# Where the silu gate of a Mamba layer is applied: 24 of 32 feature tiles move from the second projection to the first

**Profile.** The page is one execution under the profiler, slowest core; times in us unless marked ns, Lnnn a source line. Parts: engine busy times, 40 slices in busy tenths (PEclk is TensorE's granted clock), DMA queues, the critical chain, the costliest instruction groups (busy, mean ns, idle before and its releaser), DMA issues.

```text
span 4529.2 us, 72698 instructions; the slowest of 8 cores (4509.6 to 4529.2 us)
## 1 busy us (share of the span) xinstructions
PE 4382.2 (97%) x23412; PEld 2063.9 (46%) x23412; DVE 2318.9 (51%) x3493; ACT 1464.3 (32%) x2589; POOL 1629.0 (36%) x1510
## 2 busy tenths in 40 slices
PE   7999999999999999999999789999999999999996
PEld 3444554544444444444444334444444444444442
DVE  0256666766676766667675254433332333233344
ACT  0044545555555555555544121112121211110000
POOL 1023434343434343434333311114442344334455
PEclk9999999999999999999999899999999999999998
DMA  9555555556466465565532978758785777678885
GB/s 163 104 93 108 110 101 107 106 98 110 96 111 112 92 116 104 99 109 103 105 72 65 204 168 202 201 169 240 231 245 159 226 221 231 176 215 277 276 259 188
DMA packets 375710, 698.81 MB, mean 154 GB/s; under 512 B 101256, under 2 KB 220168, under 8 KB 343176
## 3 DMA queue, kind: packets, MB, share of 16 engines
q1 hardware_dynamic: 290520, 399.22, 32.1%
q0 software_dynamic: 20304, 177.49, 25.0%
q10 hardware_dynamic: 64512, 117.47, 7.2%
HBM read 668.08 MB, written 245.37 MB: 202 GB/s over the span
## 4 chain that ended last, share of the span: by engine, by line
PE 53%; DVE 15%; ACT 14%; issue 8%; DMA 3%; POOL 3%; SPq 3%; DVEq 1%; ACTq 1%; POOLq 0%
PE PS L754 36%; PE PS L664 13%; DVE AR L1008 9%; ACT L845 3%; ACT L870 3%; POOL AR L1253 3%; SPq L502 2%; ACT AR L804 2%; ACT AR L868 2%; DVE AR L1051 2%; DVE AR L1048 1%; DVE AR L1039 1%; ACT AR L854 1%; DMA AR<-wu_bf 1%; ACT AR L845 1%
## 5 line engine op out<-in xcount | busy, mean ns | idle before, releaser
L664 PE MATMUL PS<-AR 128*128 128x512 bf16 x10240 | 2258.9, 380 | 27.8 <-DMA AR<-xt 26.8
L754 PE MATMUL PS<-AR 128*128 128x512 bf16 x8192 | 1815.1, 381 | 45.6 <-DVE AR L1074 35.2
L664 PEld LDWEIGHTS PS<-AR 128*128 128x128 bf16 x10240 | 997.4, 98 | 1193.1 <-issue 37.1
L754 PEld LDWEIGHTS PS<-AR 128*128 128x128 bf16 x8192 | 792.4, 98 | 1032.2 <-issue 108.9
L1008 DVE SCALAR_TENSOR_TENSOR AR<-AR 128x256 f32<-128x256 bf16 x1152 | 716.1, 629 | 182.9 <-ACT AR L804 99.2
L1276 POOL TENSOR_TENSOR AR<-AR 128x512 f32<-128x512 f32 x248 | 361.9, 1459 | 1134.0 <-ACT AR L905 1130.6
L1105 DVE TENSOR_TENSOR AR<-PS,AR 128x512 f32<-128x512 f32 x256 | 177.0, 691 | 1043.0 <-PE PS L754 1043.0
L905 ACT ACTIVATE AR<-AR 128x512 f32<-128x512 f32 x256 | 161.3, 630 | 1237.8 <-DVE AR L1105 1230.1
L1253 POOL TENSOR_TENSOR AR<-AR 128x512 f32<-128x512 f32 x128 | 162.1, 1267 | 833.7 <-DVE AR L1051 833.7
L946 DVE CAST AR<-PS 128x512 bf16<-128x512 f32 x320 | 218.1, 681 | 232.6 <-PE PS L664 232.3
L845 ACT ACT_TABLE_LOAD x127 | 162.9, 1283 | 482.5 <-DVE AR L1008 482.5
(11 more groups left out here) (119 smaller groups left out, 2871.9 us busy)
## 6 DMA issues: line engine op xcount, KB each, us to landing
AR<-win_t POOLq DMA_DIRECT2D x80, 1024.0 KB, 11.6
AR<-wu_bf SPq DMA_DIRECT2D x75, 1024.0 KB, 7.5
AR<-wo_bf SPq DMA_DIRECT2D x64, 1024.0 KB, 7.2
wo_bf<-wout_t POOLq DMA_DIRECT2D x32, 1024.0 KB, 17.4
wu_bf<-wup_t POOLq DMA_DIRECT2D x32, 1024.0 KB, 17.4
AR<-xt SPq DMA_DIRECT2D x128, 256.0 KB, 6.1
r_sp<-AR ACTq DMA_DIRECT2D x128, 256.0 KB, 6.2
AR<-r_sp SPq DMA_DIRECT2D x128, 256.0 KB, 6.9
```

The source lines that it names most:

```text
L664: mm = e.matmul(ps[0:128, 0:TT], wtile(i)[:, dc * 128:(dc + 1) * 128], xsl(it, dc), start=(dc == 0), stop=(dc == 31))
L754: mm = e.matmul(ps[0:128, 0:TT], w2(tile_of[G], dc), ysl(tt, dc), start=(dc == 0 and mat == 0), stop=(dc == 31))
```

**Starting point.**

| what | value |
|---|---|
| median of 3 runs | 4534.5 us |
| the profiled execution: its own time, its span | 4531.05 us, 4529.2 us |
| spans of the 8 cores | 4509.6 to 4529.2 us |
| granted TensorE clock, mean, each core | 0.986 to 0.989 |
| TensorE matmul busy | 4382.2 us (97%) |
| VectorE busy | 2318.9 us (51%) |
| ScalarE busy | 1464.3 us (32%) |
| GpSimd busy | 1629.0 us (36%) |

**Task.**

```python
proj = hidden @ in_proj_w.T                  # 2048 x 4096 by 4096 x 10304: gate | hbc | dt
xBC  = silu(causal_conv4(hbc))
y    = ssm_scan(xBC, dt) + x * D             # 64 heads of 64, 8 groups
yn   = rms_norm_per_group(y) * norm_weight   # 2048 x 4096
yn   = yn * silu(gate)
h1   = layernorm(hidden + yn @ out_proj_w.T)
out  = layernorm(h1 + ffn(h1))               # W_up 4096 x 4096, with a rank-8 LoRA of one of 4 experts
```

**Patch.** For gate tiles 0 to 23 ScalarE reads the finished product from PSUM and writes its silu to the buffer that the cast wrote to. A transposed load brings the `yn` tile of the same features and tokens, VectorE multiplies the two and `norm_weight`, and the product is stored to `gate_sp`. For these tiles the second stage loads the finished operand from `gate_sp` straight into `ysl`. Tiles 24 to 31 go the old way. The gate tiles now start one group of the scan later in the order, the second weight tile of the second stage has a buffer of its own and is loaded in the first stage, the small matrix `bstT` is loaded after it, and the scan's temporary `ytmp` has one buffer in place of two.

```diff
-    ytmp = [f32v(O_YTMP + 2048 * i, 512) for i in range(2)]
+    ytmp = f32v(O_YTMP, 512)
+    ybuf = [bfv(O_YTMP + 2048 + 1024 * i, 512) for i in range(2)]
...
-        return bfv(O_PH + 18432 + n * 1024, 512) if n < 32 else ysl(2, n - 32)
+        return bfv(O_PH + 24576 + n * 1024, 512) if n < 8 else ysl(2, 16 + n)
...
+    w_one = bfv(O_LR + 9472, 4096)
...
-        if g > 0:
+        if g > 1:
...
+    gated = [m for m, (i, it) in enumerate(order) if tiles[i][0] == "g" and tiles[i][1] < 24]
+    gated_no = {m: j for j, m in enumerate(gated)}
...
+    t_gm = []
+    for j, m in enumerate(gated):
+        i, it = order[m]
+        t_sg = next((max(4 * m + 4.1, t + 2.95) for t in t_unit if t + 5.05 >= 4 * m + 4.1), 4 * m + 4.1)
+        t_sg = t_sg if t_sg < 4 * m + 6.5 else 4 * m + 4.1
+        t_y = max(4 * m + 0.6, t_gm[j - 2] + 0.1 if j >= 2 else 0)
+        t_gm.append(max(t_sg + 0.8, t_y + 2.6))
+        assert t_unit[NCH * (tiles[i][1] // 4) + 4 * it + 3] + 9 < t_y and t_gm[j] + 0.5 < 4 * m + 19
+        steps += [(t_y, 1, ("yt", m)), (t_sg, 1, ("sg", m)), (t_gm[j], 1, ("gm", m)), (t_gm[j] + 0.5, 1, ("gs", m))]
+
     t_gate = 4.0 * (m_of[79, 0] + 1)
-    steps += [(t_gate + 0.1 + 0.75 * ic, 1, ("gy", ic)) for ic in range(32)]
+    steps += [(t_gate + 0.1 + 0.1 * ic, 1, ("gy", ic)) for ic in range(32)]
+    steps.append((4.0 * NM - 26, 2, ("w21",)))
...
-    for n in range(32, 64):
-        gates_at[(n - 32) * 6 // 32].append(n)
-    for n in range(64, 32 * NT):
-        gates_at[6 + (n - 64) * 4 // 5].append(n)
+    for n in range(8, 16):
+        gates_at[(n - 8) * 6 // 8].append(n)
+    for n in range(16, 8 * NT):
+        gates_at[6 + (n - 16) * 3].append(n)
...
         def load_y(tt, ic):
-            e.dma_start(ysl(tt, ic), rows(yn_sp, II, tt * TT, TT, ic * 128, 128), transpose=True).then_inc(
-                d_gy[tt][ic // 8], 16)
+            if ic < 24:
+                e.dma_start(ysl(tt, ic), rows(gate_sp, L, ic * 128, 128, tt * TT, TT)).then_inc(d_gy[tt][ic // 8], 16)
+            else:
+                e.dma_start(ysl(tt, ic), rows(yn_sp, II, tt * TT, TT, ic * 128, 128), transpose=True).then_inc(
+                    d_gu[tt], 16)
...
+                if m in gated_no:
+                    continue
+                e.wait_ge(v_ev, cast_no(m) + 1)
...
+            elif kind == "yt":
+                m, = n
+                i, it = order[m]
+                ic, j = tiles[i][1], gated_no[m]
+                for s in range(2):
+                    e.wait_ge(d_yn[s], 16 * ((NCH * (ic // 4) + 4 * it + 4) // 2))
+                if j >= 2:
+                    e.wait_ge(v_gm, j - 1)
+                e.dma_start(ybuf[j % 2], rows(yn_sp, II, it * TT, TT, ic * 128, 128), transpose=True).then_inc(
+                    d_ytr[j % 2], 16)
+            elif kind == "gs":
+                m, = n
+                i, it = order[m]
+                e.wait_ge(v_gm, gated_no[m] + 1)
+                e.dma_start(rows(gate_sp, L, tiles[i][1] * 128, 128, it * TT, TT), evac[m % 4]).then_inc(
+                    d_ev[m % 4], 16)
...
+                    for s in range(4):
+                        e.wait_ge(d_ev[s], 16 * ev_count(s, m_last[71]))
+                    e.wait_ge(p_mm, m_of[79, 0] + 1)
+                if ic == 24:
                     for i in range(2):
                         e.wait_ge(d_yn[i], 16 * NU // 2)
-                    e.wait_ge(p_mm, m_of[79, 0] + 1)
                 load_y(0, ic)
...
+            elif kind == "w21":
+                e.wait_ge(GY.sem, GY.all(NU))
+                e.wait_ge(VY.sem, VY.all(NU))
+                e.wait_ge(PY.sem, PY.all(NU))
+                e.wait_ge(AY.sem, AY.all(NU))
+                e.wait_ge(d_pc, 16 * 64)
+                load_w(1)
...
-        for n in range(1, 6):
+        for n in range(2, 6):
...
-            load_y(1, n)
+            load_y(1, (24 + n) % 32)
...
+            if 12 <= G < 60:
+                if G == 36:
+                    e.wait_ge(p_g, last_of[5] + 1)
+                load_y(2 + (G - 12) // 24, (G - 12) % 24)
...
+                        if before[m] in gated_no:
+                            e.wait_ge(a_sg, gated_no[before[m]] + 1)
+                        else:
+                            e.wait_ge(v_ev, cast_no(before[m]) + 1)
...
-                    e.wait_ge(v_gt, tt * 32 + dc + 1)
+                    if dc >= 24:
+                        e.wait_ge(v_gt, tt * 8 + dc - 23)
+                    elif dc % 8 == 0:
+                        e.wait_ge(d_gy[tt][dc // 8], 16 * 8)
...
+            elif kind == "sg":
+                m, = n
+                e.wait_ge(p_mm, m + 1)
+                e.wait_ge(d_ev[m % 4], 16 * (m // 4))
+                e.activation(evac[m % 4], bank[bank_of[m]][:, 0:TT], AF.Silu).then_inc(a_sg, 1)
...
+            elif kind == "gm":
+                m, = n
+                j, ic = gated_no[m], tiles[order[m][0]][1]
+                if j == 0:
+                    e.wait_ge(d_nw, 16)
+                e.wait_ge(d_ytr[j % 2], 16 * (j // 2 + 1))
+                e.wait_ge(a_sg, j + 1)
+                e.scalar_tensor_tensor(evac[m % 4], evac[m % 4], nw_s[:, ic:ic + 1], ybuf[j % 2],
+                                       ALU.mult, ALU.mult).then_inc(v_gm, 1)
...
-        for n in range(32):
+        for n in range(8):
...
-                if u >= 2:
-                    e.wait_ge(AY.sem, AY.at(u - 2, "sq"))
-                e.tensor_tensor(ytmp[r], PSB[:, 0:512], tab_rep(1, c, g), ALU.mult).then_inc(VY.sem, 1)
+                if u >= 1:
+                    e.wait_ge(AY.sem, AY.at(u - 1, "sq"))
+                e.tensor_tensor(ytmp, PSB[:, 0:512], tab_rep(1, c, g), ALU.mult).then_inc(VY.sem, 1)
...
         def load_gates(tt):
-            for ic in range(32):
-                if ic == 0 or ic == 30:
+            for ic in range(24, 32):
+                if ic == 24 or ic == 30:
 
                     for s in range(4):
-                        e.wait_ge(d_ev[s], 16 * ev_count(s, m_last[77] if ic == 0 else m_of[79, tt]))
-                e.dma_start(gbuf(tt * 32 + ic), rows(gate_sp, L, ic * 128, 128, tt * TT, TT)).then_inc(
-                    d_gg[tt][ic // 8], 16)
+                        e.wait_ge(d_ev[s], 16 * ev_count(s, m_last[77] if ic == 24 else m_of[79, tt]))
+                e.dma_start(gbuf(tt * 8 + ic - 24), rows(gate_sp, L, ic * 128, 128, tt * TT, TT)).then_inc(
+                    d_gg[tt], 16)
...
+            if G == last_of[1] + 2:
+                e.wait_ge(p_g, last_of[1] + 1)
+                e.dma_start(bstT, rows(loraB_st, DM, 0, 32, 0, DM)).then_inc(d_bst, 16)
```

More of the change, by code:

```diff
@@ L266, in build_mamba @@
     d_gt = [sem(f"d_gt{i}") for i in range(4)]
-    d_gy = [[sem(f"d_gy{i}{k}") for k in range(4)] for i in range(2)]
-    d_gg = [[sem(f"d_gg{i}{k}") for k in range(4)] for i in range(2)]
+    d_gy = [[sem(f"d_gy{i}{k}") for k in range(3)] for i in range(NT)]
+    d_gu = [sem(f"d_gu{i}") for i in range(2)]
+    d_gg = [sem(f"d_gg{i}") for i in range(2)]
+    d_ytr = [sem(f"d_ytr{i}") for i in range(2)]
+    a_sg, v_gm = sem("a_sg"), sem("v_gm")
     d_wex = [sem(f"d_wex{i}") for i in range(4)]
@@ L346, in build_mamba, with cast_no @@
                     [("h", 32 + g), ("h", 40 + g)] + [("h", g * 4 + k) for k in range(4)]) for g in range(8)]
+    def cast_no(m):
+        return m - sum(k < m for k in gated)
     def ev_count(s, m):
@@ L424, in w2 @@
             return rw[:, dc * 128:(dc + 1) * 128] if dc < 24 else xw[:, (dc - 24) * 128:(dc - 23) * 128]
-        b = wex[n - 2] if 2 <= n < 6 else wbf[n % 2 if n < N3 else (n - N3) % 3]
+        b = w_one if n == 1 else wex[n - 2] if 2 <= n < 6 else wbf[n % 2 if n < N3 else (n - N3) % 3]
         return b[:, dc * 128:(dc + 1) * 128]
@@ L513, in sync_prog @@
                 k, t = tiles[i]
-                e.wait_ge(v_ev, m + 1)
+                if m in gated_no:
+                    continue
+                e.wait_ge(v_ev, cast_no(m) + 1)
                 dst = rows(hbc_sp, L, t * 128, 128, it * TT, TT) if k == "h" else rows(
@@ L578, in load_gate @@
         def load_gate(n):
-            tt, ic = n // 32, n % 32
+            tt, ic = n // 8, 24 + n % 8
             s4 = n % 4
-            if n >= 68:
+            if n >= 20:
                 e.wait_ge(v_gt, n - 3)
-            else:
-                e.wait_ge(v_gt, 32)
             e.dma_start(gtile[s4], rows(gate_sp, L, ic * 128, 128, tt * TT, TT)).then_inc(d_gt[s4], 16)
@@ L604, in load_ln @@
             else:
-                e.wait_ge(v_gt, 32 * NT)
+                e.wait_ge(v_gt, 8 * NT)
             G = gidx[k, ic, tt]
@@ L615, in sync_prog @@
         for n in range(32):
-            load_y(1, n)
+            load_y(1, (24 + n) % 32)
             if n % 6 == 5:
                 load_res(n // 6 + 2)
-        for n in range(64, 68):
+        for n in range(16, 20):
             load_gate(n)
-        ngate = 68
+        ngate = 20
         for G in range(NG):
@@ L627, in sync_prog @@
```

(42 more changed lines are left out.)

**Estimate beforehand.** The prediction took TensorE to bound the kernel nearly everywhere, except at the seam between the stages, where arriving transposed yn tiles bind. It summed 4534.5 - 51 + 8 = 4491.5, about 4491 us, with a range of 4467 to 4535.

**Outcome.** About level: a run takes 0.37% more time than it did.

| | before | after |
|---|---|---|
| median of 12 runs | 4533.72 us | 4551.34 us |
| ratio of the times, 95% interval | | 1.0037 (1.0020 to 1.0054) |
| profiled execution: its own time, its span | 4531.05, 4529.2 us | 4550.67, 4549.1 us |
| spans of the 8 cores | 4509.6 to 4529.2 us | 4515.9 to 4549.1 us |
| first matmul of the second stage, mean over the cores | 2537.1 us | 2603.2 us |

The forecast was 4491 us; the kernel became 0.37% slower. The last three rows hold the whole result: on the slowest core of each the second stage gained 51 us and the first lost 71. On the mean over the cores the first lost 66 us and the second gained 54.

The account below looks back on a forecast made before the run.

Parts of the forecast that it names:

- The seam between the stages: Passage from first to second stage, 2530 to 2800 us: TensorE's loss falls from 61 us to some 10, gaining 51.
- the term of the first stage: First stage: transposed loads landing late beside moving weights, passed on by in-order VectorE, cost 8 us.
- the late transposed loads: First stage: loads land in 4.6 us against about 5 allowed; some come late beside weights, and VectorE passes that on.
- off TensorE's path: First stage: VectorE's and ScalarE's added work costs TensorE nothing unless it delays a bank's release or the scan's chain.
- up to 96 more table loads: ScalarE in the first stage: up to 96 table loads of 1.28 us; with 96 silus of 614 ns, some 180 us.
- shares of busy time: First stage: VectorE is busy 278 of 400 us and ScalarE half the time, where the added work lands.
- The swap on VectorE: First stage: a 745 ns multiplication replaces a 681 ns cast 96 times, adding 6 us.
- The rival outcome in the forecast: First stage: loads some 5 us late nearly every time cost 150 us, about 4635 us; slower by over 2% had chance 0.07.

**Why the prediction was wrong.**

**The seam between the stages: right.** The forecast took the 61 us of TensorE's time lost at the passage from the first to the second stage down to 10, a gain of 51 us. Measured: 8 us lost in place of 61, and a second stage 51 us shorter on the slowest core (1988.8 to 1937.6 us). With the gating of the first stage left out, and the second stage still taking these 24 tiles ready-made, the kernel took 4477.15 us in the one execution that can be compared.

**The failed step is the term of the first stage, "For this I take 8 us".** It measured 66 us on the mean core (first matmul of the second stage at 2603.2 us against 2537.1) and 71 us on the slowest. With it the sum would have been 4549.5 to 4554.5 us, against 4551.34 measured. This is the main cause of the outcome: gating inside the first stage costs more TensorE time than the seam gives back. With no gating there the first stage ended at 2536.0 us. The 8 us priced the late transposed loads alone, and these cost 18 us or more. The silu, its table loads and the multiplication stood in the sum at nothing, as work off TensorE's path, and most of the other 48 us is theirs.

**What the 66 us are.** Leaving out the transposed loads but for the first two gave 18 us, a plain copy for the silu (no table) 15 us, and both together 35 us. Moving the multiplication some 2 us later, with both out, gave 9 us more on the mean core, part of it from a late load that was left. Leaving the multiplication out gave another 25 us. The stage then ended at 2534.4 us, 3 us earlier than before the change, with 96 casts fewer. The forecast allowed up to 96 more table loads. Silu and exponential made 57 that were not there before, but the convolution's silu needed 29 fewer, so 28 came. The forecast said that all this was off TensorE's path unless it delayed a bank or the scan's chain. It did delay both: on the slowest core TensorE waited 24 us for banks and 28 us for the scan's products, which had waited 0.5 us before.

**The reasoning behind it: shares of busy time.** VectorE busy for 278 of 400 us and ScalarE half the time were read as room. But each engine takes its work in one fixed order, and the scan's chain passes ScalarE, VectorE, TensorE and GpSimd once per unit, some 17.4 us (115 units in 2000 us), in step with TensorE. Work put in that order ahead of the chain's next step can delay the chain even on an engine that is idle 30% of the time. One pair of kernels prices it cleanly: 96 multiplications that hardly wait, 97.5 us of VectorE's work, ended the stage 25 us later than none. With VectorE's casts put back in front of the silus, 65 us of work more, the stage ended 34 us later than in the changed kernel, but that edit also made each silu wait for its cast. A plain copy on ScalarE, with no load, no multiplication and no cast on VectorE for these products, cost nothing.

**The swap on VectorE was mis-sized too.** The forecast set a 745 ns multiplication against a 681 ns cast, 6 us in all. In the first stage the multiplication took 898 ns on the mean (742 at the least, 1526 at most), 21 us more than 96 casts.

**The late loads were seen, and their size was not.** The forecast set the median landing, 4.6 us, against 5 us that the order allows. The order allows more: the multiplication stands at least 4.3 quarters of a product behind its load, some 8.5 us, and yet six to twelve of 96 loads per core came later still, by up to 12.3 us each, 33 to 74 us of VectorE's time. They were not luck alone: all eight cores waited at the same six multiplications, the 2nd, 6th, 13th, 25th, 49th and 86th. The rest differed from core to core, and of the three cores with ten to twelve waits two ended the first stage last. The time on the chip is that of the slowest core, and the cores' ends of the first stage, 7 us apart before, were 20 apart. With all these loads but the first two left out they were still 16 apart, because these two came late, on one core so late that VectorE stood 16.8 us for the first. The rival outcome in the forecast, 4635 us from stalls at nearly every load, had the right mechanism and too many stalls.

**TensorE's waits for the bank.** The 24 us looked like a cost of ScalarE's reading. With ScalarE still reading, by a plain copy, and no multiplication on VectorE they were 3.9 us and the stage lost nothing. With the multiplication only moved some 2 us later they fell from 23.4 to 10.3 us on one core, while the scan's waits grew by 8 us and the stage ended at the same time. With VectorE's cast put back they nearly vanished (2.0 us), the waits for the scan's products and the convolution grew by 48 us, and the kernel took 4577.91 us.

**What stays open.** The 25 us of the multiplication itself hold its time and its interplay with the 0.58 us that ScalarE's copy adds to the same order; no run separates them. Why single transposed loads came so late was not isolated either. Loads that were issued within 3 us of a pair of 1 MB transfers landed 15 to 25 us after their issue in five cases, and 6.9 and 7.6 us in two others; no run moved those transfers.

**What to carry to other kernels.**

Before work is moved from a stall into a stage that TensorE fills, find the serial chain that runs beside TensorE and the place in each engine's order where the work will stand. Busy shares do not show its slack; a run that adds only the work, or only its wait, does. Price a transfer that an in-order engine waits for by its late cases and not by its median, and look where they come: here six of them came at the same places on every core. When an added operation loads a table, count all table loads of the engine, since a neighbour may lose some. And when an edit moves a step of a static order, work out by how much it really moves.

**What the runs showed of the hardware that was not expected.**

**VectorE's multiplication of two SBUF tiles takes up to twice as long beside GpSimd.** On core 1 the 57 of the 96 that overlapped no computing instruction of GpSimd took 0.74 to 0.75 us, and all 20 that took over 0.9 us overlapped one, though not every overlap lengthened it. On core 5 one took 1.44 us from 665.36 us, while GpSimd computed from 664.22 to 668.7 us, and the next took 0.75 us from 672.86 us, with GpSimd not computing until 678.36. VectorE's timeline, then GpSimd's:

```profile
665.36 1.44 DVE L1116 SCALAR_TENSOR_TENSOR AR<-AR 128x512 bf16<-128x512 bf16 x1 [6.50 <-DMA AR<-yn_sp]
...
672.86 0.75 DVE L1116 SCALAR_TENSOR_TENSOR AR<-AR 128x512 bf16<-128x512 bf16 x1
```

```profile
664.22 1.04 POOL L1301 TENSOR_TENSOR AR<-AR 128x512 bf16<-128x512 bf16 x1 [3.93 <-ACT AR L914]
665.22 1.04 POOL L1302 TENSOR_TENSOR AR<-AR 128x512 bf16<-128x512 bf16 x1
666.22 1.49 POOL L1308 TENSOR_TENSOR AR<-AR 128x512 f32<-128x512 bf16 x1
...
678.36 1.57 POOL L1330 TENSOR_TENSOR AR<-AR 128x512 f32<-128x512 f32 x1 [8.26 <-DVE AR L1127]
```

The cast from PSUM that it replaced took 0.68 to 0.69 us each time. The Trainium skill, GPSIMD Engine Reference, section "1. Specifications", says that GpSimd shares its SBUF interfaces with VectorE, with contention for VectorE's instructions that have two SBUF inputs; the trace agrees.

**A table load costs 1283 ns in every case, and a copy needs none.** All 43 of the silu's loads took 1283 ns, and with a copy in the silu's place all of these and the 14 of the exponential behind them were gone. Part of these loads had only moved: with the gate's silus in the order the convolution's silu loaded 98 times in place of 127. The Trainium skill, ScalarE: Activation LUTs, section "What ACT_TABLE_LOAD costs", gives about 1283 ns for the load; the trace agrees. It adds about 1380 ns of draining for every switch. This the trace does not show: on core 5 a copy ended at 628.62 us, the load behind it began at 628.64, and the exponential at 629.93.

**SyncE can be held while it issues a transposed load.** Issues on core 5's queue, two in 2.60 us, then one 6.79 us long, then one of 1.11:

```profile
609.68 2.60 SPq L552 DMA_TRANSPOSE AR<-yn_sp  x2
...
619.90 6.79 SPq L552 DMA_TRANSPOSE AR<-yn_sp  x1
...
631.01 1.11 SPq L552 DMA_TRANSPOSE AR<-yn_sp  x1
```

While the third issue was held, the second load had not landed: it took 17.9 us from its issue, and VectorE's second multiplication waited 6.62 us for it, until 629.08. The held load itself landed 10.7 us after 619.90 and nobody waited for it. Two 1 MB transfers had been issued on GpSimd's queue at 610.5 and 611.1 us. The Trainium skill, DMA: Bandwidth & Descriptors, section "Issuing engines are not separate DMA queues", says that transfers of all issuing engines run on the same 16 DMA engines and interleave; that the late load ran beside them is in the trace, that they made it late is not shown.
